# A recurrent network on one core: turning columns are zeroed in a copy of the state, ahead of the product, instead of in the product

## The chip, the cores and the metric

The kernel runs on one core of a Trainium2 chip. The metric is the device time of one execution in microseconds (us). Engines are named as in the profile: PE is TensorE, PEld its weight loads, DVE is VectorE, ACT is ScalarE, POOL is GpSimd, SP is SyncE. A name with a q (DVEq, SPq) is the sequencer of an engine, which handles semaphore, register and branch instructions and issues DMAs.

## The reference: what is computed

A gated recurrent unit over 512 histories of up to 256 items. The history tensor is 512 x 256 item numbers, the lengths are 512 numbers from 0 to 255, the embedding has 64 columns and the state has 128.

```
g = sigmoid([x_t, h] @ gate_kernel + gate_bias);  r, u = split(g)
c = tanh([x_t, r * h] @ cand_kernel + cand_bias)
h_new = u * h + (1 - u) * c
h = where(t < seq_lens, h_new, h)
```

The output is the last state of each history, 512 x 128.

## The kernel before, in words

**Lanes, columns and turns.** The state is held transposed: 128 partitions of the state by 128 columns of histories. There are two lanes, 0 and 1, each one tile `h[lane]` of 128 x 128 in float32. The 512 histories are sorted by length. Each column of a lane first runs one of the 256 longer histories and, when that has ended, a second, shorter one. The moment at which a column changes over is its turn. Turns lie only on boundaries of a quad (four steps). The DRAM table `turn_dram` has one row for each quad, with a 1 for each column that turns there and 0 elsewhere, as int32. SP loads the row of the coming quad, spread over all partitions, into the tile `turn_now`. A column whose histories have ended is held by a large bias row (`bias_rows`, loaded from `ended_dram`), so that its update gate is 1.

**What a turn does.** Two things are needed when columns turn. `put_away` (L832) copies the finished state into `first_final[lane]` under the mask `turn_now`. `drop` (L837) zeroes the turning columns, so that the second history starts from zero. It does so in `kept`, the product u * h of the turning step, under the same mask and from a tile of zeros. Both are predicated copies of 128 x 128.

**Step, half, quad, double.** A step runs on both lanes. A half is two steps, for which the products with the items (`x_side`, L460, L462, L464) are made together; `half(j, ...)` has j = 0 for the first half of a quad and j = 1 for the second. A double is two quads, thus eight steps, and is the body of the loops. There are 32 doubles and four steps ahead of them. Lane 1 holds the less long of the longer histories and begins to turn first. VectorE's program has the body in four kinds: turns in no lane, in lane 1 only, in both lanes (one double), in lane 0 only. The argument `turning` tells which. Within a kind, every quad has its turn instructions, whatever the row holds.

**Operations of one step on one lane.** Each engine works in a fixed order written out by hand:

- TensorE: `reset` (RC<-h) and `update` (U<-h), both of w_h with h; `candidate` (RC<-rh); all at L479.
- ScalarE: r_gate (L575), u_gate (L579), cand (L583), one activation each.
- VectorE: `reset` makes rh = r_gate * h (L818); `keep` makes kept = u_gate * h (L823); `blend` makes fresh = (u_gate - 1) * cand (L842); `new_state` makes h = kept - fresh (L847).

For each step VectorE's `half` runs: reset(0), blend(1), new_state(1), keep(0), blend(0), new_state(0), reset(1), then `low_part` if it is the first step, keep(1), and `low_part` if it is the second. `low_part` (L766, x_parts) takes the rest of the items that the rounded part left over; one works on partitions 0 to 63 of its inputs and one on partitions 64 to 127. Lane 1 thus runs about half a step behind lane 0. TensorE's `half` opens each half's tail with two transposes of items (xT, L452).

**Where a turn stands before.** In the second step of a quad's second half, `put_away` and `drop` of lane 0 and `put_away` of lane 1 stand between keep(0) and blend(0). The `drop` of lane 1 stands at the opening of the next half, between reset(0) and blend(1). Ahead of each stand standalone semaphore instructions on the sequencer of VectorE (L831, L836, L859, L866): a wait for the row, and a wait for the state or the product.

**SP's queue.** In each quad SP waits for `s_fresh[1]` (the first blend of lane 1 in the next quad has ended, so that the row is free), loads the next row of `turn_now` (L284, 128 KB), and then waits twice for `s_xu` to load the `bias_rows` of a half (L289).

Of the kernel before, what the change touches and what calls it, by code (L numbers as in the profile page):

```python
# [29 lines left out]
P = 128  # L30
LANES = 2
# [6 lines left out]
def gru_kernel(nc, item_his, seq_lens, embedding, gate_kernel, gate_bias, cand_kernel, cand_bias, out):  # L38
# [26 lines left out]
    with ctx:  # L65
# [80 lines left out]
        kept = [sb(f"kept{l}", [P, P], F32) for l in range(LANES)]  # L146
        cand = [sb(f"cand{l}", [P, P], F32) for l in range(LANES)]
# [62 lines left out]
        s_rh = [sem(f"rh_ready{l}") for l in range(LANES)]  # L210
        s_kept = [sem(f"kept_ready{l}") for l in range(LANES)]
# [38 lines left out]
        def _(sp):  # L250
# [62 lines left out]
            with sp.Fori(0, m) as d:  # L313
                for e in range(2):
                    quad = 2 * d + 1 + e
                    sp.wait_ge(s_fresh[1], 8 * d + 4 * e + 5)
                    sp.sem_inc(s_sp_seen, 1)
                    sp.wait_ge(s_turn, 32 * d + 16 * e + 16)
                    sp.sem_inc(s_sp_seen, 1)
                    load_turn(quad + 1)  # L320
                    for j in range(2):
                        k = 4 * d + 2 + 2 * e + j
                        sp.wait_ge(s_xu, k + 1)
                        sp.sem_inc(s_sp_seen, 1)
                        load_ended(j, 8 * d + 4 * e + 2 * j + 8)
# [312 lines left out]
        def _(dve):  # L638
# [190 lines left out]
            def put_away(lane, s):  # L829
                dve.wait_ge(s_h[lane], s + 1)  # L830
# [3 lines left out]
            def drop(lane, count):  # L834
                dve.wait_ge(s_kept[lane], count)
                dve.sem_inc(s_turn_seen, 1)  # L836
                return nc.vector.copy_predicated(kept[lane][:, :], turn_now[:, lane, :], zeros[:, :])  # L837
# [12 lines left out]
            def half(j, s, turning, last_of_1, row_before, row_after):  # L850

                for step in range(HALF_STEPS):
                    now = s + step
                    begins = row_before is not None and step == 0
                    ends = row_after is not None and step == HALF_STEPS - 1
                    reset(0, now)
                    if begins and 1 in turning:
                        dve.wait_ge(s_turn, row_before)
                        dve.sem_inc(s_turn_seen, 1)  # L859
                        drop(1, now + 1)  # L860
                    blend(1, now + 1)
                    new_state(1, now + 1)
                    keep(0, now)
                    if ends and turning:
                        dve.wait_ge(s_turn, row_after)
                        dve.sem_inc(s_turn_seen, 1)  # L866
                    if ends and 0 in turning:
                        put_away(0, now)
                        drop(0, now + 1)
                    if ends and 1 in turning:  # L870
                        put_away(1, now)
                    blend(0, now + 1)
                    new_state(0, now + 1)
                    reset(1, now)
                    if step == 0:
                        dve.wait_ge(s_hi[0], now + 1)
                        low_part(j, 0)
                    keep(1, now)
                    if ends and last_of_1:
                        drop(1, now + 2)  # L880
# [4 lines left out]
            def double(d, turning, last_of_1=False):  # L885

                for i in range(RING):
                    quad_row_landed = 32 * d + 16 * (i // 2)
                    half(i % 2, 8 * d + 2 * i + 4, turning, last_of_1 and i == RING - 1,
                         quad_row_landed + 16 if i % 2 == 0 else None, quad_row_landed + 32 if i % 2 == 1 else None)  # L890

            half(0, 0, (0, 1), False, None, None)
            half(1, HALF_STEPS, (0, 1), False, None, 16)
# [6 lines left out]
            double(lane_0_begins, (0, 1), last_of_1=True)  # L900
# [33 lines left out]
```

## Time and profile before

| what | value |
|---|---|
| median of 3 runs | 808.57 us (808.0 to 808.73) |
| profiled execution, its own time | 808.48 us |
| its span in the profile | 806.7 us |
| PE busy | 748.3 us, 93% of the span |
| DVE busy | 717.4 us, 89% |
| ACT busy | 500.2 us, 62% |
| POOL busy | 551.8 us, 68% |
| granted TensorE clock in the span's slices | full (9 or more tenths in all 40) |

The profiled execution takes 1.8 us more than its span, which lies around it. Busy shares count the length of each instruction; successive instructions of one engine may overlap, so that the distance from start to start is shorter than the length. The timeline lists the instructions of an engine in order of time, with the start in us from the beginning of the span, the length, and the line. Semaphore and register instructions of a sequencer are not in the timeline; they show as distance between others.

### The profile page before, as it was taken

The numbers are of one execution on the slowest core, as the hardware profiler recorded it, in microseconds if no ns is written. First come the engines' busy times: TensorE is split into PE (matmuls) and PEld (weight loads), VectorE is DVE, ScalarE is ACT, GpSimd is POOL, SyncE is SP. The second block draws the span as 40 slices with busy tenths as digits, with TensorE's granted clock in tenths as the row PEclk, the third lists the DMA queues.
The fourth block names the chain that finished last, engine by engine and source line by source line (L and its number), as shares of the span: only waits on it lengthen the run. The fifth ranks groups of instructions, "written<-read, shape, count | busy, mean of one in ns | idle before, by whom it ended". The sixth has DMA issues, their size and how long they took to land.

```text
span 806.7 us, 20351 instructions
## 1 busy us (share of the span) xinstructions
PE 748.3 (93%) x5794; PEld 670.1 (83%) x5794; DVE 717.4 (89%) x2534; ACT 500.2 (62%) x1835; POOL 551.8 (68%) x692
## 2 busy tenths in 40 slices
PE   1079999999999999999999999999999999999998
PEld 0069978999989999999888888888888888888887
DVE  7889988999988999999899999999999999999996
ACT  1136656666666666666666666666666666666664
POOL 6757776777777777777677767676667676776740
PEclk9999999999999999999999999999999999999999
DMA  2654897444888647668657333533335353443320
GB/s 85 76 26 39 29 38 39 37 37 31 35 35 36 35 34 36 36 38 29 37 34 38 30 33 38 35 30 36 36 31 35 34 37 34 31 36 35 31 27 21
DMA packets 31271, 29.21 MB, mean 36 GB/s; under 512 B 11290, under 2 KB 22556, under 8 KB 31260
## 3 DMA queue, kind: packets, MB, share of 16 engines
q0 software_dynamic: 17088, 17.86, 48.2%
q1 hardware_dynamic: 14172, 11.23, 4.5%
q8 instruction: 3, 0.05, 0.0%
q14 instruction: 8, 0.07, 0.0%
HBM read 27.67 MB, written 1.38 MB: 36 GB/s over the span
## 4 chain that ended last, share of the span: by engine, by line
PE 75%; DVE 8%; ACT 6%; DMA 5%; issue 4%; POOL 1%; SPq 0%; DVEq 0%; POOLq 0%
PE RC L479 31%; PE U L479 11%; PE RC L460 7%; PE RC L464 6%; PE RC L462 6%; DMA bias_rows<-ended_dram 4%; PE xT L452 3%; PE U L464 3%; PE U L460 3%; PE U L462 3%; ACT x_parts L570 2%; DVE h L847 2%; ACT u_gate L579 1%; ACT r_gate L575 1%; DVE fresh L842 1%
## 5 line engine op out<-in xcount | busy, mean ns | idle before, releaser
L389 POOL DMA_INDIRECT x_raw<-in_L_rec_embedding_dram,item_now x528 | 509.0, 964 | 212.0 <-issue 162.8
L575 ACT ACTIVATE r_gate<-RC 128x128 f32<-128x128 f32 x521 | 144.8, 278 | 191.9 <-PE RC L479 191.9
L479 PE MATMUL RC<-rh,w_h 128*128 128x128 f32 x1040 | 228.3, 301 | 5.0 <-DVE rh L818 4.8
L479 PE MATMUL RC<-h,w_h 128*128 128x128 f32 x1042 | 217.1, 290 | 9.5 <-DVE h L847 7.6
L479 PE MATMUL U<-h,w_h 128*128 128x128 f32 x1040 | 201.6, 276 | 0.0
L460 PE MATMUL RC<-x_parts,w_x_hi 128*128 128x256 f32 x523 | 191.6, 366 | 4.4 <-DMA bias_rows<-ended_dram 4.2
L479 PEld LDWEIGHTS RC<-h,w_h 128*128 128x128 f32 x1042 | 161.1, 194 | 23.6 <-DVE h L847 19.4
L479 PEld LDWEIGHTS RC<-rh,w_h 128*128 128x128 f32 x1040 | 156.0, 189 | 27.2 <-DVE rh L818 7.0
L579 ACT ACTIVATE u_gate<-U 128x128 f32<-128x128 f32 x520 | 143.4, 276 | 49.7 <-PE U L479 46.5
L847 DVE TENSOR_TENSOR h<-kept,fresh 128x128 f32<-128x128 f32 x521 | 153.3, 294 | 17.9
L818 DVE TENSOR_TENSOR rh<-r_gate,h 128x128 f32<-128x128 f32 x520 | 153.5, 295 | 13.5 <-ACT r_gate L575 9.1
L823 DVE TENSOR_TENSOR kept<-u_gate,h 128x128 f32<-128x128 f32 x520 | 151.8, 292 | 14.2 <-ACT u_gate L579 0.7
L842 DVE SCALAR_TENSOR_TENSOR fresh<-u_gate,cand 128x128 f32<-128x128 f32 x521 | 152.0, 292 | 12.2 <-ACT cand L583 2.2
L479 PEld LDWEIGHTS U<-h,w_h 128*128 128x128 f32 x1040 | 160.4, 194 | 0.0
L583 ACT ACTIVATE cand<-RC 128x128 f32<-128x128 f32 x520 | 144.6, 278 | 19.6 <-PE RC L479 7.7
L464 PE MATMUL RC<-bias_rows,bias_w 128*128 128x256 bf16 x523 | 148.5, 284 | 0.0
L462 PE MATMUL RC<-x_parts,w_x_lo 128*128 128x256 f32 x523 | 146.2, 280 | 0.0
L766 DVE TENSOR_TENSOR x_parts<-xT,x_parts 64x256 fp32r<-64x256 f32 x264 | 111.4, 422 | 15.0 <-ACT x_parts L570 2.2
L570 ACT CAST x_parts<-xT 64x256 fp32r<-64x256 f32 x264 | 96.9, 367 | 20.7 <-PE xT L452 17.5
L460 PEld LDWEIGHTS RC<-x_parts,w_x_hi 128*128 128x128 f32 x523 | 100.9, 193 | 9.5 <-DMA bias_rows<-ended_dram 5.5
L462 PEld LDWEIGHTS RC<-x_parts,w_x_lo 128*128 128x128 f32 x523 | 101.0, 193 | 0.0
L460 PE MATMUL U<-x_parts,w_x_hi 128*128 128x256 f32 x261 | 95.3, 365 | 0.0
(120 smaller groups left out, 533.3 us busy)
## 6 DMA issues: line engine op xcount, KB each, us to landing
x_raw<-in_L_rec_embedding_dram,item_now POOLq DMA_INDIRECT x528
turn_now<-turn_dram SPq DMA_DIRECT2D x65, 128.0 KB
bias_rows<-ended_dram SPq DMA_DIRECT2D x132, 1.0 KB
ranked<-sorted_dram SPq DMA_DIRECT2D x1, 516.0 KB, 3.6
records<-in_r_item_his_dram SPq DMA_DIRECT2D x1, 512.0 KB, 5.0
ended_dram<-ended SPq DMA_DIRECT2D x5, 64.0 KB, 5.6
len_row_i<-in_r_seq_lens_dram SPq DMA_DIRECT2D x1, 256.0 KB, 3.3
turn_dram<-turns SPq DMA_DIRECT2D x2, 128.0 KB, 4.6
```

Of the source, the lines that this page charges most:

```text
L389: pool.indirect_dma_start(x_raw[b][:, c, :], None, embedding[:, :], bass.IndirectOffsetOnAxis(item_now[b][:, c:c + 1], 0)).then_inc(s_x[b] ...
L460: nc.tensor.matmul(out_cols, w_x_hi[:, w], operand, start=start, stop=False, skip_group_check=True)
L462: nc.tensor.matmul(out_cols, w_x_lo[:, w], operand, start=False, stop=False, skip_group_check=True)
L464: return nc.tensor.matmul(out_cols, bias_w[:, w], bias_rows[j][:, pair(lane)], start=False, stop=False, skip_group_check=True)
L479: return nc.tensor.matmul(out_cols, w_h[:, w], operand, start=False, stop=True, skip_group_check=True)
L575: nc.scalar.activation(r_gate[lane][:, :], RC[lane][j][:, r_col(step)], ACT.Sigmoid).then_inc(s_r[lane], 1)
L579: nc.scalar.activation(u_gate[lane][:, :], U[lane][:, r_col(step)], ACT.Sigmoid).then_inc(s_u[lane], 1)
L583: nc.scalar.activation(cand[lane][:, :], RC[lane][j][:, c_col(step)], ACT.Tanh).then_inc(s_c[lane], 1)
L818: nc.vector.tensor_tensor(rh[lane][:, :], r_gate[lane][:, :], h[lane][:, :], ALU.mult).then_inc(s_rh[lane], 1)
L823: nc.vector.tensor_tensor(kept[lane][:, :], u_gate[lane][:, :], h[lane][:, :], ALU.mult).then_inc(s_kept[lane], 1)
L842: nc.vector.scalar_tensor_tensor(fresh[lane][:, :], u_gate[lane][:, :], 1.0, cand[lane][:, :], ALU.subtract, ALU.mult).then_inc(s_fresh[la ...
L847: nc.vector.tensor_tensor(h[lane][:, :], kept[lane][:, :], fresh[lane][:, :], ALU.subtract).then_inc(s_h[lane], 1)
```

## The change

Turning columns are no longer zeroed in `kept`. A new tile `staying[lane]` takes the state with the turning columns set to zero (`stay`, one scalar_tensor_tensor: (turn_now == 0) * h), before the turning step's update gate is needed. `keep_staying` then makes kept = u_gate * staying in place of `keep`. For lane 0 `stay` stands in the first step of the second half, ahead of `low_part`; for lane 1 between keep(0) and blend(0) of the second step. `put_away` of lane 0 moves ahead of keep(0); `put_away` of lane 1 moves between blend(0) and new_state(0). The wait for the row moves to the first step of the second half. Because the semaphore `s_staying` counts for each quad, a lane that does not turn in this kind of double gets a semaphore increment per quad instead. SP waits for the last keep of lane 1 instead of its next blend before it loads the next row. 

```
-                    sp.wait_ge(s_fresh[1], 8 * d + 4 * e + 5)
+                    sp.wait_ge(s_kept[1], 8 * d + 4 * e + 5)
...
-            def drop(lane, count):
-                dve.wait_ge(s_kept[lane], count)
+            def stay(lane, count):
+
+                dve.wait_ge(s_h[lane], count)
                 dve.sem_inc(s_turn_seen, 1)
-                return nc.vector.copy_predicated(kept[lane][:, :], turn_now[:, lane, :], zeros[:, :])
+                nc.vector.scalar_tensor_tensor(staying[lane][:, :], turn_now[:, lane, :], 0.0, h[lane][:, :],
+                                               ALU.is_equal, ALU.mult).then_inc(s_staying[lane], QUAD_STEPS)
+
+            def keep_staying(lane, s):
+                dve.wait_ge(s_staying[lane], s + 1)
+                dve.sem_inc(s_turn_seen, 1)
+                dve.wait_ge(s_u[lane], s + 1)
+                nc.vector.tensor_tensor(kept[lane][:, :], u_gate[lane][:, :], staying[lane][:, :],
+                                        ALU.mult).then_inc(s_kept[lane], 1)
...
-            def half(j, s, turning, last_of_1, row_before, row_after):
+            def half(j, s, turning, row_landed):
 
                 for step in range(HALF_STEPS):
                     now = s + step
-                    begins = row_before is not None and step == 0
-                    ends = row_after is not None and step == HALF_STEPS - 1
+                    turns_0 = j == 1 and 0 in turning
+                    turns_1 = j == 1 and 1 in turning
                     reset(0, now)
-                    if begins and 1 in turning:
-                        dve.wait_ge(s_turn, row_before)
-                        dve.sem_inc(s_turn_seen, 1)
-                        drop(1, now + 1)
                     blend(1, now + 1)
                     new_state(1, now + 1)
-                    keep(0, now)
-                    if ends and turning:
-                        dve.wait_ge(s_turn, row_after)
-                        dve.sem_inc(s_turn_seen, 1)
-                    if ends and 0 in turning:
-                        put_away(0, now)
-                        drop(0, now + 1)
-                    if ends and 1 in turning:
-                        put_away(1, now)
+                    if step == 1 and turns_0:
+                        put_away(0, now + 1)
+                        keep_staying(0, now)
+                    else:
+                        keep(0, now)
+                    if step == 1 and turns_1:
+                        stay(1, now + 1)
                     blend(0, now + 1)
+                    if step == 1 and turns_1:
+                        put_away(1, now + 1)
                     new_state(0, now + 1)
                     reset(1, now)
+                    if step == 0 and j == 1 and turning:
+                        dve.wait_ge(s_turn, row_landed)
+                        dve.sem_inc(s_turn_seen, 1)
+                    if step == 0 and turns_0:
+                        stay(0, now + 2)
                     if step == 0:
                         dve.wait_ge(s_hi[0], now + 1)
                         low_part(j, 0)
-                    keep(1, now)
-                    if ends and last_of_1:
-                        drop(1, now + 2)
+                    if step == 1 and turns_1:
+                        keep_staying(1, now)
+                    else:
+                        keep(1, now)
+                    if step == 1 and j == 1:
+                        for lane in range(LANES):
+                            if lane not in turning:
+                                dve.sem_inc(s_staying[lane], QUAD_STEPS)
                     if step == 1:
                         dve.wait_ge(s_hi[1], now + 1)
                         low_part(j, 1).then_inc(s_lo, 2)
```

## Rows read from the trace of the kernel before

**Rows 1.** Busy time and count of each engine, from the page.

```profile
PE 748.3 (93%) x5794; PEld 670.1 (83%) x5794; DVE 717.4 (89%) x2534; ACT 500.2 (62%) x1835; POOL 551.8 (68%) x692
```

**Rows 2.** Windows, three runs of doubles: length, then busy time (instructions) per engine.

```profile
404.58:567.05 162.47, 160.77 (x1234) 142.51 (x1233) 147.62 (x533) 106.00 (x392) 114.92 (x141) 1.00 0.45 34
567.05:591.16 24.11, 22.89 (x178) 20.35 (x177) 21.76 (x81) 15.19 (x56) 16.98 (x21) 1.00 0.40 33
591.16:777.08 185.92, 180.44 (x1410) 161.92 (x1409) 169.87 (x609) 121.43 (x448) 129.98 (x161) 1.00 0.40 34
```

**Rows 3.** Windows of two single halves, ordinary and with a turn of lane 1.

```profile
497.52:503.08 5.57, 5.57 (x46) 5.07 (x45) 4.92 (x19) 3.82 (x14) 3.89 (x5) 1.00 0.36 45
503.08:509.09 6.01, 5.88 (x46) 5.11 (x45) 5.61 (x21) 3.78 (x14) 4.31 (x7) 1.00 0.39 23
```

**Rows 4.** The chain in order of time, 497 to 510 us: start, us, what.

```profile
505.87 0.31 DVE first_final L832
```

**Rows 5.** VectorE timeline of an ordinary half: start, length, engine, line, operation.

```profile
499.97 0.29 DVE L823 TENSOR_TENSOR kept<-u_gate,h 128x128 f32<-128x128 f32 x1
500.23 0.29 DVE L842 SCALAR_TENSOR_TENSOR fresh<-u_gate,cand 128x128 f32<-128x128 f32 x1
500.56 0.29 DVE L847 TENSOR_TENSOR h<-kept,fresh 128x128 f32<-128x128 f32 x1
500.82 0.29 DVE L818 TENSOR_TENSOR rh<-r_gate,h 128x128 f32<-128x128 f32 x1
501.04 0.29 DVE L823 TENSOR_TENSOR kept<-u_gate,h 128x128 f32<-128x128 f32 x1
501.37 0.43 DVE L766 TENSOR_TENSOR x_parts<-xT,x_parts 64x256 fp32r<-64x256 f32 x1
501.83 0.29 DVE L818 TENSOR_TENSOR rh<-r_gate,h 128x128 f32<-128x128 f32 x1
```

**Rows 6.** VectorE timeline of a half in which lane 1 turns.

```profile
503.59 0.29 DVE L818 TENSOR_TENSOR rh<-r_gate,h 128x128 f32<-128x128 f32 x1
503.96 0.42 DVE L766 TENSOR_TENSOR x_parts<-xT,x_parts 64x256 fp32r<-64x256 f32 x1
...
504.62 0.29 DVE L818 TENSOR_TENSOR rh<-r_gate,h 128x128 f32<-128x128 f32 x1
...
505.18 0.29 DVE L847 TENSOR_TENSOR h<-kept,fresh 128x128 f32<-128x128 f32 x1
505.54 0.29 DVE L823 TENSOR_TENSOR kept<-u_gate,h 128x128 f32<-128x128 f32 x1
505.87 0.31 DVE L832 COPY_PREDICATED first_final<-turn_now,h 128x128 f32<-128x128 int32 x1
506.08 0.28 DVE L842 SCALAR_TENSOR_TENSOR fresh<-u_gate,cand 128x128 f32<-128x128 f32 x1
506.40 0.29 DVE L847 TENSOR_TENSOR h<-kept,fresh 128x128 f32<-128x128 f32 x1
...
507.58 0.29 DVE L818 TENSOR_TENSOR rh<-r_gate,h 128x128 f32<-128x128 f32 x1
507.82 0.37 DVE L837 COPY_PREDICATED kept<-turn_now,zeros 128x128 f32<-128x128 int32 x1
508.11 0.28 DVE L842 SCALAR_TENSOR_TENSOR fresh<-u_gate,cand 128x128 f32<-128x128 f32 x1
```

**Rows 7.** TensorE timeline of the same stretch.

```profile
502.17 0.49 PE L479 MATMUL RC<-rh,w_h 128*128 128x128 f32 x2
...
507.93 0.49 PE L479 MATMUL RC<-rh,w_h 128*128 128x128 f32 x2
```

**Rows 8.** VectorE timeline at the start of a loop pass.

```profile
336.16 0.34 DVE L818 TENSOR_TENSOR rh<-r_gate,h 128x128 f32<-128x128 f32 x1
336.53 0.42 DVE L766 TENSOR_TENSOR x_parts<-xT,x_parts 64x256 fp32r<-64x256 f32 x1
```

**Rows 9.** Timeline of the DMA issues of SP.

```profile
508.78 0.34 SPq L284 DMA_DIRECT2D turn_now<-turn_dram  x1
```

More of the change, by code:

```diff
@@ L146, in gru_kernel @@
         kept = [sb(f"kept{l}", [P, P], F32) for l in range(LANES)]
+        staying = [sb(f"staying{l}", [P, P], F32) for l in range(LANES)]
         cand = [sb(f"cand{l}", [P, P], F32) for l in range(LANES)]
@@ L210, in gru_kernel @@
         s_rh = [sem(f"rh_ready{l}") for l in range(LANES)]
+        s_staying = [sem(f"staying_ready{l}") for l in range(LANES)]
         s_kept = [sem(f"kept_ready{l}") for l in range(LANES)]
@@ L824, in keep, with put_away @@
                                         ALU.mult).then_inc(s_kept[lane], 1)
-            def put_away(lane, s):
-                dve.wait_ge(s_h[lane], s + 1)
+            def put_away(lane, count):
+                dve.wait_ge(s_h[lane], count)
                 dve.sem_inc(s_turn_seen, 1)
                 nc.vector.copy_predicated(first_final[lane][:, :], turn_now[:, lane, :], h[lane][:, :])
-            def drop(lane, count):
-                dve.wait_ge(s_kept[lane], count)
+            def stay(lane, count):
+                dve.wait_ge(s_h[lane], count)
                 dve.sem_inc(s_turn_seen, 1)
-                return nc.vector.copy_predicated(kept[lane][:, :], turn_now[:, lane, :], zeros[:, :])
+                nc.vector.scalar_tensor_tensor(staying[lane][:, :], turn_now[:, lane, :], 0.0, h[lane][:, :],
[6 more added lines that the diff above has]
+                                        ALU.mult).then_inc(s_kept[lane], 1)
             def blend(lane, count):
@@ L883, in half, with double @@
                         low_part(j, 1).then_inc(s_lo, 2)
-            def double(d, turning, last_of_1=False):
+            def double(d, turning):
                 for i in range(RING):
[L888 to L893, printed above, removed]
+                    half(i % 2, 8 * d + 2 * i + 4, turning, 32 * d + 16 * (i // 2) + 32)
+            half(0, 0, (0, 1), None)
+            half(1, HALF_STEPS, (0, 1), 16)
             with dve.If(lane_1_begins > 0):
@@ L899, in _ @@
                     double(d, (1,))
-            double(lane_0_begins, (0, 1), last_of_1=True)
+            double(lane_0_begins, (0, 1))
             with dve.If(m > lane_0_begins + 1):
```

## The prediction, as it was made before the result

> **What bounds the kernel now.** I read the page's busy shares first: TensorE 93%, VectorE 89% [rows 1]. By length both look full, but successive VectorE instructions overlap: rh at 500.82 and kept at 501.04 start 0.22 us apart though each lasts 0.29, and only dependent ones (fresh, then h) stand 0.33 apart [rows 5]. So VectorE has some air, and what matters is where in its order something is put in. Next I cut the span at the item transposes, once per half. An ordinary half takes 5.57 us, a half in which lane 1 turns 6.01 [rows 3]. An ordinary double is then 4 x 5.57 = 22.28 us. Seven doubles with turns of lane 1 take 162.47 us, 23.21 each; the one with both lanes 24.11; eight with lane 0 185.92, 23.24 each [rows 2]. The counts of VectorE's instructions tell the kinds apart (533/7 = 76, 81, 609/8 = 76). With a first double of lane 1 and a last one of lane 0 outside these windows, turns cost 8 x 0.93 + 1.83 + 9 x 0.96 = 17.9 us of the run. That is all that the change can win: the other 14 doubles run at the ordinary pace, set by the round h, r_gate, rh, cand, fresh, h through three engines and TensorE's fixed order. The chain of work confirms the place: in the turning half it leaves TensorE and goes through the copy to first_final on VectorE [rows 4].
>
> **Why a turn costs that.** Lane 1: ordinary kept to h of lane 0 is 500.56 - 499.97 = 0.59 us [rows 5]; with put_away between them it is 506.40 - 505.54 = 0.86 [rows 6], 0.27 late. Then drop stands ahead of lane 1's blend: rh 507.58, drop 507.82, fresh 508.11 [rows 6], where fresh would have followed 0.22 behind rh: 0.31 more, most of which shows. Together 0.44 by rows 3. Three sequencer instructions (a register value and two waits) make kept to first_final 0.33 instead of 0.22; two make rh to drop 0.24 [rows 6]. So one costs about 0.11 us on the sequencer, and one alone behind a running operation is hidden in the 0.22.
>
> **The change, lane 1 (16 halves in doubles with lane 1 only).** Start from kept at 505.54 [rows 6]. staying at +0.22 (one wait, hidden) = 505.76; I take it as an ordinary three-operand operation, next start +0.22. fresh 505.98. put_away +0.22 = 506.20. Its successor comes 0.21 later (505.87 to 506.08), so h is at 506.41; it could have gone at +0.33 and loses 0.10. Before, h was at 506.40: nothing is won up to here, one copy before blend was replaced by one product before and one copy behind it. rh +0.22 = 506.63, kept 506.85, x_parts +0.32 to 0.33 = 507.17, rh +0.46 (501.37 to 501.83) = 507.63, where before had 507.58. But now no drop follows. TensorE takes rh 0.34 to 0.35 later (501.83 to 502.17, 507.58 to 507.93 [rows 5 to 7]): 507.98. From there an ordinary half has 503.08 - 502.17 = 0.91 to the next transposes [rows 3, 7], since fresh (507.85) and h (508.17) are in time: 508.89. Before it was 509.09 [rows 3]: 0.19 saved per half, 16 x 0.19 = 3.0 us.
>
> **Lane 0 (18 halves in doubles with lane 0 only).** stay moves into the first step, behind rh at 503.59 [rows 6]. There a row value, a wait for the row, perhaps another register value (count now + 2 is not used elsewhere in this step) and a wait for h stand ahead of it: 0.33 as before put_away, or 0.42, so 503.92 or 504.01. Then x_parts, which ordinarily starts at 503.96. Does it wait for all of staying, or only for a pitch? At a loop start rh ran until 336.50 and x_parts started at 336.53 [rows 8], and behind kept it comes at +0.32 though one wait would allow less [rows 5]; so I take the whole 0.29 plus 0.03: 504.24 or 504.33, which is 0.28 or 0.37 late. kept and rh follow as late: x_parts to rh was 504.62 - 503.96. TensorE already waits for that rh, so it is on the path. put_away now stands ahead of kept: h 505.18 becomes 505.46 or 505.55, first_final +0.22, kept +0.21 = 505.89 or 505.98, fresh +0.22 = 506.11 or 506.20 against 505.80 ordinarily (505.54 + 0.26). So 0.31 or 0.40 late in all, of which I count 0.29 to 0.39 at the next transposes, against 0.48 before (0.96 / 2). Saving 0.19 or 0.10, mean 0.145; 18 x 0.145 = 2.6 us.
>
> A rule of the Trainium skill bears on this step. VectorE: DVE Perf Modes, section Two Vector instructions with no wait between them, says that an instruction whose inputs or output start in another quadrant of partitions than those of the one before is held until all earlier ones have ended. x_parts is such a one (it writes from partition 64), staying is not. Rows 8 agree; by the opposite reading lane 0 would save 0.10 more per half.
>
> **Both lanes (2 halves) and the head (1 half).** With lane 0's lateness at kept (0.35 to 0.44), then staying 0.22, fresh 0.22, first_final 0.22, h 0.21: h is 0.63 to 0.72 late and the half costs about 0.62 against 1.83 / 2 = 0.92. Saving 2 x 0.3 = 0.6. The head's turning half has no drop of lane 1 before; it loses about 0.1.
>
> **What is added elsewhere.** In the 14 doubles without turns, 28 halves get two semaphore increments between kept and x_parts. With the wait already there that makes three standalone instructions, 0.33 to 0.35, where x_parts is held to +0.32 anyway: 0.03 each, 0.8 us. In halves with one turning lane it is two, 0.24, hidden under the 0.32. If x_parts could start sooner than its hold, that cover would be gone. The wait for the row moves 2 us earlier (to behind rh at 503.59), hidden there for lane 1 by ScalarE's part of the items, since x_parts waits until 503.96 anyhow. The row is asked for earlier too: SP issued it at 508.78 [rows 9], 0.96 after the drop at 507.82; on the last keep of lane 1 (a start before x_parts at 507.13, so about 506.8, plus 0.29 and the same 0.37 of SP) it is some 1.3 us earlier. Behind it in SP's queue stand the two loads of bias_rows, whose own wait comes later, so they go at the same time or up to 0.3 earlier. No wait changes sign; I count 0.
>
> **Sum.** 3.0 + 2.6 + 0.6 - 0.1 - 0.8 = 5.3 us of the profiled execution's 808.48 (span 806.7 and 1.8 around it), which lies 0.1 under the median 808.57. Forecast 803.2 us.
>
> **The rivals.**
> 1. Forecast, 801 to 805: chance 0.65.
> 2. No change, 808.5: a turn keeps its two extra VectorE operations, 40 staying for 40 drops, and only the number counts. For it: VectorE's 89%. Against: rows 5 and 6, where a copy in one place costs 0.27 and the same operations elsewhere fall into waits. The Trainium skill's page VectorE: DVE Perf Modes, section Rules for kernel authors, says to minimise the count of operations, not of semaphores; this would be its result. 0.06.
> 3. Slower: the semaphore increments show in full. x_parts at +0.32 might be the sequencer's own time and not a hold; then 28 x 0.22 + 34 x 0.11 = 9.9 us (34: the halves with one turning lane) against 3.0 + 2.6 + 0.6 - 0.1 = 6.1: 812.3. It turns the sign from 60% of the increments showing. Against: rows 8. 0.09.
> 4. staying is dearer. No row shows this operation on an int32 mask. Nearest are fresh, same kind on float32 (0.29, pitch 0.22 where nothing depends), and the masked copies (0.30 to 0.37). If it held its neighbours it would cost 0.1 more on lane 1 and a little on lane 0: 16 x 0.1 to 0.2, about 2.5 us less saved, 806. I take fresh's value, for it has the same number of operands. Below nothing it cannot be, since it must be issued. 0.12.
> 5. More is won: x_parts is not held by staying, and no second register value. Lane 0 then saves 0.29 per half, 2.6 us more: 800.5. 0.08.
>
> **How the numbers follow.** About 0.2% (1.6 us) is what a measurement of this kernel can tell from no change. Rivals 1, 4 and 5 are faster: 0.85, a little of rival 4 falling within 0.2%, so faster 0.84, same 0.07, slower 0.09. The range from 800.0 to 807.2 holds rivals 1 and 4 and part of 5, 0.82 together; its ends are the two unknown costs, the hold of x_parts and the price of staying.
>
> **What the profile after would show.** Windows: doubles without turns 22.28 to 22.35; with lane 1 about 22.8; with lane 0 about 23.0. Timeline, lane 1: staying 0.22 behind kept, h 0.87 behind kept, and fresh of lane 1 0.22 behind rh in the next half. Lane 0: x_parts 0.32 behind staying, 0.28 to 0.37 later than ordinary. No copy on `kept`. Wrong would be: x_parts more than 0.36 behind kept in doubles without turns (rival 3), staying's successor 0.32 behind it on lane 1 (rival 4), turning doubles still at 23.2 (rival 2), or a wait of VectorE for turn_now's landing, which I exclude.

## The result, and the profile after

The changed kernel takes 801.1 us (median of 4 runs, 800.17 to 801.47), the kernel before 808.65 us (4 runs, 808.0 to 809.03). The ratio is 0.9906, 95% interval 0.9889 to 0.9923: 7.5 us or 0.9% faster. The forecast was 803.2 with a range from 800.0 to 807.2.

The page of the profile after (its span is 799.4 us), busy times and counts; [rows 1] are those of before:

```profile
PE 744.4 (93%) x5794; PEld 669.7 (84%) x5794; DVE 712.9 (89%) x2534; ACT 501.2 (63%) x1835; POOL 552.2 (69%) x692
```

VectorE has the same 2534 instructions, yet the span is 7.3 us shorter (806.7 before). No operation was saved; what changed is where they stand.

The windows of the profile after, cut at the same places as [rows 2]. First the 14 doubles without turns, then seven with lane 1, the one with both lanes, and eight with lane 0. Columns: window, length, busy time (instructions) of PE, PEld, DVE, ACT and POOL, granted clock, DMA share, GB/s:

```profile
63.19:381.19 318.00, 314.11 (x2466) 284.52 (x2465) 285.66 (x1009) 213.20 (x784) 232.09 (x287) 1.00 0.69 35
403.93:562.50 158.57, 157.56 (x1234) 141.57 (x1233) 145.53 (x533) 106.18 (x392) 114.46 (x140) 1.00 0.50 35
562.50:585.79 23.29, 22.66 (x178) 20.20 (x177) 21.44 (x81) 15.18 (x56) 16.64 (x21) 1.00 0.45 34
585.79:769.90 184.10, 180.43 (x1410) 162.33 (x1409) 168.81 (x609) 121.94 (x448) 131.53 (x161) 1.00 0.44 34
```

The whole span, by such windows of both profiles (the gain is before less after):

| stretch | before | after | gain |
|---|---|---|---|
| head, up to the first double | 62.71 | 63.19 | -0.49 |
| 14 doubles, no turns | 317.82 | 318.00 | -0.19 |
| first double of lane 1 | 24.06 | 22.74 | 1.32 |
| seven doubles, lane 1 | 162.47 | 158.57 | 3.90 |
| one double, both lanes | 24.11 | 23.29 | 0.83 |
| eight doubles, lane 0 | 185.92 | 184.10 | 1.82 |
| rest | 29.60 | 29.51 | 0.09 |

By single halves (medians): an ordinary one 5.57 us as before; one in which lane 1 turns 5.77 (before 6.03); lane 0, 5.92 (6.06); both, 6.08 (6.49). The windows also hold some halves that a wait for a DMA has stretched, so the gains of the table are not just the medians' gains times their number.

VectorE's timeline after, half in which lane 1 turns, from the turning step of lane 0 to the opening of the next half. It answers to [rows 6]. Columns: start, length, engine, line, operation:

```profile
502.54 0.29 DVE L825 TENSOR_TENSOR kept<-u_gate,h 128x128 f32<-128x128 f32 x1
502.75 0.29 DVE L841 SCALAR_TENSOR_TENSOR staying<-turn_now,h 128x128 f32<-128x128 int32 x1
502.95 0.28 DVE L854 SCALAR_TENSOR_TENSOR fresh<-u_gate,cand 128x128 f32<-128x128 f32 x1
503.15 0.30 DVE L835 COPY_PREDICATED first_final<-turn_now,h 128x128 f32<-128x128 int32 x1
503.36 0.28 DVE L859 TENSOR_TENSOR h<-kept,fresh 128x128 f32<-128x128 f32 x1
503.56 0.29 DVE L820 TENSOR_TENSOR rh<-r_gate,h 128x128 f32<-128x128 f32 x1
503.76 0.29 DVE L848 TENSOR_TENSOR kept<-u_gate,staying 128x128 f32<-128x128 f32 x1
504.08 0.43 DVE L768 TENSOR_TENSOR x_parts<-xT,x_parts 64x256 fp32r<-64x256 f32 x1
504.54 0.35 DVE L820 TENSOR_TENSOR rh<-r_gate,h 128x128 f32<-128x128 f32 x1
504.81 0.28 DVE L854 SCALAR_TENSOR_TENSOR fresh<-u_gate,cand 128x128 f32<-128x128 f32 x1
```

Kept 502.54, then staying, fresh, first_final and h at 0.21, 0.20, 0.20 and 0.21: queued independent instructions start every 0.20 to 0.21 us, whatever their kind. h is 0.82 behind kept (0.86 before, 0.59 in an ordinary half). The last fresh of the listing follows rh by 0.27 with no drop between them, where it was 0.53 before.

The same view, a half in which lane 0 turns, from its first step on:

```profile
661.06 0.29 DVE L820 TENSOR_TENSOR rh<-r_gate,h 128x128 f32<-128x128 f32 x1
661.48 0.29 DVE L841 SCALAR_TENSOR_TENSOR staying<-turn_now,h 128x128 f32<-128x128 int32 x1
661.80 0.42 DVE L768 TENSOR_TENSOR x_parts<-xT,x_parts 64x256 fp32r<-64x256 f32 x1
662.23 0.29 DVE L825 TENSOR_TENSOR kept<-u_gate,h 128x128 f32<-128x128 f32 x1
...
663.17 0.30 DVE L835 COPY_PREDICATED first_final<-turn_now,h 128x128 f32<-128x128 int32 x1
663.37 0.29 DVE L848 TENSOR_TENSOR kept<-u_gate,staying 128x128 f32<-128x128 f32 x1
663.61 0.29 DVE L854 SCALAR_TENSOR_TENSOR fresh<-u_gate,cand 128x128 f32<-128x128 f32 x1
663.94 0.29 DVE L859 TENSOR_TENSOR h<-kept,fresh 128x128 f32<-128x128 f32 x1
```

staying starts 0.42 behind rh, behind four register and semaphore instructions; it is the dearer of the two cases that the prediction left open. It ends at 661.77 and x_parts starts at 661.80: x_parts was held until the end of staying. It stands 0.74 behind rh, where it ordinarily stands 0.37 behind it ([rows 6], 503.59 to 503.96). In the second step the copy stands ahead of the new keep.

A double without turns, where the two increments are new ahead of x_parts:

```profile
278.07 0.29 DVE L825 TENSOR_TENSOR kept<-u_gate,h 128x128 f32<-128x128 f32 x1
278.39 0.42 DVE L768 TENSOR_TENSOR x_parts<-xT,x_parts 64x256 fp32r<-64x256 f32 x1
```

x_parts is 0.32 behind kept, just as in [rows 5] (0.33).

SP's timeline, the issue of the turn row; it answers to [rows 9]:

```profile
504.44 0.34 SPq L286 DMA_DIRECT2D turn_now<-turn_dram  x1
```

It comes 0.10 before the rh that opens the next half (504.54). Before it came 1.20 behind that rh (508.78 against 507.58). The row is thus asked for 1.3 us earlier, and the `bias_rows` load that follows in SP's queue goes out 1.6 us behind it instead of 0.67.

### The profile page after: what moved, and what is told of

Read it like the earlier page. It is cut to its first block, busy times and chain, and to the rows that moved or that the text cites. A ratio compares the mean times of both kernels' runs of the same rounds, so it can differ in the third digit from the quotient of the medians.

```text
span 799.4 us, 20453 instructions
## 1 busy us (share of the span) xinstructions
PE 744.4 (93%) x5794; PEld 669.7 (84%) x5794; DVE 712.9 (89%) x2534; ACT 501.2 (63%) x1835; POOL 552.2 (69%) x692
## 4 chain that ended last, share of the span: by engine, by line
PE 77%; DVE 10%; DMA 5%; ACT 3%; issue 3%; POOL 1%; DVEq 0%; SPq 0%; POOLq 0%
PE RC L481 32%; PE U L481 12%; PE RC L462 7%; PE RC L466 7%; PE RC L464 6%; DMA bias_rows<-ended_dram 4%; PE U L466 3%; PE U L462 3%; PE U L464 3%; PE xT L454 3%; DVE fresh L854 2%; DVE h L859 1%; DVE x_parts L768 1%; ACT cand L585 1%; DVE staying L841 1%
## 5 line engine op out<-in xcount | busy, mean ns | idle before, releaser
L825 DVE TENSOR_TENSOR kept<-u_gate,h 128x128 f32<-128x128 f32 x480 | 140.6, 293 | 13.6 <-ACT u_gate L581 0.6
```

The source lines that it names most:

```text
L825: nc.vector.tensor_tensor(kept[lane][:, :], u_gate[lane][:, :], h[lane][:, :], ALU.mult).then_inc(s_kept[lane], 1)
```

## The experiments

All edits are to the changed kernel, except where it is said. Each experiment's kernel before ran on the same chip. Medians in us.

**e1_late_row** gives SP its old wait for the row back.

```
-                    sp.wait_ge(s_kept[1], 8 * d + 4 * e + 5)
+                    sp.wait_ge(s_fresh[1], 8 * d + 4 * e + 5)
```

> The changed kernel with one part undone: SP waits for the next blend of lane 1 again before it loads the next turn row. If the gain is all in VectorE's order (my theory), the time stays at 801 us and the doubles keep 22.30, 22.66 and 22.98 us. If the earlier row load gave part of the gain, by keeping clear of the bias rows, the time rises by 1 to 2 us and TensorE's waits for bias_rows grow from 3.9 us.

Measured: 802.54 against 808.28, ratio 0.9924 (0.9907 to 0.9941), where the change has 0.9906. Turning halves are those of the changed kernel (5.77 and 5.92). The second part of the expectation came only half true: the time rose, but TensorE's waits for `bias_rows` stayed at 3.9 us (60 to 790 us), and those of its weight loads rose from 3.9 to 5.2. Of the 1.6 us between the two spans, 0.66 lies in the head, where the granted clock rose to full 1.0 us later (54.0 against 53.0), and 1.0 in the eight doubles with lane 1. Alone e1 left open whether the early load is worth anything, so it was repeated (e11 below).

**e2_copy_ahead** puts the copy of lane 1 ahead of lane 0's blend, directly behind stay.

```
                     if step == 1 and turns_1:
                         stay(1, now + 1)
+                        put_away(1, now + 1)
                     blend(0, now + 1)
-                    if step == 1 and turns_1:
-                        put_away(1, now + 1)
```

> The changed kernel, but the put_away of lane 1 stands ahead of lane 0's blend, directly behind staying, instead of in the gap between blend and new_state. Placement theory: both extra operations are then paid at a pitch of 0.20 us, kept to h becomes 3 x 0.20 + 0.33 = 0.93 to 0.94 us instead of 0.815, so 0.12 us more for each of the 19 halves in which lane 1 turns, 2.3 us in all, 803.4. If only the number of operations counts, the time stays at 801.1.

Measured: 803.32 against 808.28, ratio 0.994 (0.9923 to 0.9956). VectorE's timeline of e2, the turning step:

```profile
503.38 0.29 DVE L825 TENSOR_TENSOR kept<-u_gate,h 128x128 f32<-128x128 f32 x1
503.58 0.28 DVE L841 SCALAR_TENSOR_TENSOR staying<-turn_now,h 128x128 f32<-128x128 int32 x1
503.79 0.29 DVE L835 COPY_PREDICATED first_final<-turn_now,h 128x128 f32<-128x128 int32 x1
503.99 0.28 DVE L854 SCALAR_TENSOR_TENSOR fresh<-u_gate,cand 128x128 f32<-128x128 f32 x1
504.31 0.29 DVE L859 TENSOR_TENSOR h<-kept,fresh 128x128 f32<-128x128 f32 x1
```

h is 0.93 behind kept, not 0.82. The wait from fresh to h is 0.32, and in e2 nothing fills it. The half takes 5.85 instead of 5.77. So the place of the copy, in the gap between fresh and the h that depends on it, is worth 0.09 us per half, a third of lane 1's gain of 0.26.

**e3_stay_in_gap** moves the stay of lane 0 out of the first step, into the gap between lane 1's fresh and h in the second.

```
                     blend(1, now + 1)
+                    if step == 1 and turns_0:
+                        stay(0, now + 1)
                     new_state(1, now + 1)
...
-                    if step == 0 and turns_0:
-                        stay(0, now + 2)
```

> The changed kernel, but the stay of lane 0 stands in the second step, between lane 1's blend and new_state, instead of ahead of x_parts in the first step. Placement theory: x_parts is no longer late, h of lane 1 is 0.10 late (TensorE has 0.13 to spare for it), then first_final and kept 0.20 each; fresh about 0.12 late. A half with a turn of lane 0 costs 0.12 instead of 0.35 over the ordinary 5.567, so 0.23 x 21 = 4.8 us less, about 796.3. If the stay costs the same wherever it stands, 801.1. If its semaphore makes keep_staying wait (0.29 and a wait on the sequencer), 798 to 800.

Measured: 795.21 against 808.28, ratio 0.984 (0.9823 to 0.9856): 13 us below the kernel before and the fastest of all. VectorE's timeline of e3, second step of a half with lane 0, then the window of its eight doubles with lane 0 (columns as above):

```profile
647.56 0.29 DVE L854 SCALAR_TENSOR_TENSOR fresh<-u_gate,cand 128x128 f32<-128x128 f32 x1
647.77 0.29 DVE L841 SCALAR_TENSOR_TENSOR staying<-turn_now,h 128x128 f32<-128x128 int32 x1
647.98 0.28 DVE L859 TENSOR_TENSOR h<-kept,fresh 128x128 f32<-128x128 f32 x1
```

```profile
584.11:763.28 179.17, 179.16 (x1410) 162.79 (x1409) 165.35 (x609) 121.40 (x448) 129.76 (x160) 1.00 0.51 35
```

staying stands between fresh and the h that depends on it. From fresh to h it is 0.42, of which 0.33 would pass without staying. The half takes 5.62, 0.05 above an ordinary one, against 5.92 in the changed kernel. Eight doubles take 4.9 us less.

**e4_stay_behind** leaves stay in the first step but moves it behind x_parts.

```
-                    if step == 0 and turns_0:
-                        stay(0, now + 2)
                     if step == 0:
                         dve.wait_ge(s_hi[0], now + 1)
                         low_part(j, 0)
+                    if step == 0 and turns_0:
+                        stay(0, now + 2)
```

> The changed kernel, but the stay of lane 0 stands directly behind x_parts in the first step, not ahead of it. This takes away the waiting of x_parts for the end of staying. Placement theory with the hold: rh of the second step is late by one pitch and not by 0.37, so about 0.21 to 0.24, and a half with a turn of lane 0 costs about 0.20 instead of 0.35: 0.15 x 21 = 3.1 us less, 798. If the hold is paid at either place (staying then waits for the end of x_parts as kept does), still one pitch; if the lateness came from the register and wait instructions and not from the hold, no change, 801.1.

Measured: 796.92 against 808.28, ratio 0.9856 (0.984 to 0.9873). Timeline of VectorE in e4, first step, and the window of eight doubles:

```profile
660.78 0.42 DVE L768 TENSOR_TENSOR x_parts<-xT,x_parts 64x256 fp32r<-64x256 f32 x1
661.21 0.29 DVE L841 SCALAR_TENSOR_TENSOR staying<-turn_now,h 128x128 f32<-128x128 int32 x1
661.42 0.28 DVE L825 TENSOR_TENSOR kept<-u_gate,h 128x128 f32<-128x128 f32 x1
```

```profile
586.23:767.42 181.20, 180.38 (x1410) 162.22 (x1409) 166.66 (x610) 121.79 (x448) 131.70 (x160) 1.00 0.48 35
```

The instruction behind x_parts starts 0.43 behind it, at its end, whether that is staying (e4) or kept (the changed kernel). So staying adds only its pitch of 0.21 (the distance from its start to the next start), and its semaphore instructions pass while x_parts runs. Ahead of x_parts it added 0.42 + 0.32, less the 0.37 by which x_parts stands behind rh anyway [rows 6, 8]: 0.37. The difference is 0.16, and the half takes 5.74, 0.18 less than with stay ahead. Both costs that the prediction charged there, semaphore instructions and hold, were real, and avoidable.

**e5_lane1_part** undoes lane 0's part: keep, put_away and drop in the old order, with lane 1 as changed and the wait for the row in the first step. Lane 0 then needs no increment of `s_staying`, so doubles without turns have one increment per quad and not two.

```
+                    keep(0, now)
                     if step == 1 and turns_0:
                         put_away(0, now + 1)
-                        keep_staying(0, now)
-                    else:
-                        keep(0, now)
+                        drop(0, now + 1)
...
-                    if step == 0 and turns_0:
-                        stay(0, now + 2)
...
-                            if lane not in turning:
+                            if lane not in turning and lane == 1:
```

> Lane 1's part of the change alone: lane 0 has put_away and drop between keep and blend again, as before. By stages of the changed kernel's trace: halves with a turn of lane 1 stay at 5.767 us, halves with a turn of lane 0 go from 5.92 back to 6.06, so 0.14 x 19 = 2.7 us more than the changed kernel, 803.9. If lane 0's new place gave no gain (a rival: what stay costs ahead of x_parts eats it), 801.

Measured: 800.03 against 808.90, ratio 0.9886 (0.987 to 0.9903). Lower than expected, and no slower than the whole change. First the kernel before, kept and the copy in a turning step of lane 0:

```profile
645.63 0.29 DVE L823 TENSOR_TENSOR kept<-u_gate,h 128x128 f32<-128x128 f32 x1
645.96 0.31 DVE L832 COPY_PREDICATED first_final<-turn_now,h 128x128 f32<-128x128 int32 x1
```

Then VectorE's timeline of e5, turning step of lane 0, and the window of eight doubles with lane 0:

```profile
651.28 0.29 DVE L825 TENSOR_TENSOR kept<-u_gate,h 128x128 f32<-128x128 f32 x1
651.49 0.30 DVE L835 COPY_PREDICATED first_final<-turn_now,h 128x128 f32<-128x128 int32 x1
651.72 0.31 DVE L840 COPY_PREDICATED kept<-turn_now,zeros 128x128 f32<-128x128 int32 x1
```

```profile
585.96:769.42 183.46, 179.69 (x1410) 161.84 (x1409) 168.47 (x609) 121.04 (x448) 130.77 (x161) 1.00 0.46 35
```

The old order, yet 5.90 per half, not 6.06. The copy stands 0.21 behind kept, where it stood 0.33 in the kernel before. Of what stood between them only the wait for the row has gone; e9 below tests that alone. Zeroing early gave lane 0 nothing: its eight doubles take 184.10 with it and 183.46 without.

**e6_no_turn_work** leaves out all work of a turn: finished states aren't copied, columns aren't zeroed, and there are no increments. The waits for the row stay.

```
-                    turns_0 = j == 1 and 0 in turning
-                    turns_1 = j == 1 and 1 in turning
+                    turns_0 = False
+                    turns_1 = False
```

> No put_away, stay or increments at all: the zeroing of turning columns and the copying of finished states are left out of the computation, the waits for the row stay. This is the floor. My theory counted 17.9 us of turns in the kernel before, so every half runs at 5.567 and the time is 808.5 - 17.9 = 790.6 us, a little more for the head. If turns cost more than their own halves show, it is under 789.

Measured: 791.21 against 808.90, ratio 0.9778 (0.9762 to 0.9794): 17.7 us for all turns, where the prediction counted 17.9 from the windows. It is the time with the turns' operations at no cost, with the waits for the row still paid; e3 stands 5 us above it by the ratios.

**e7_four_increments** adds two more increments per quad in doubles without turns, ahead of x_parts, so four in all.

```
                             if lane not in turning:
                                 dve.sem_inc(s_staying[lane], QUAD_STEPS)
+                            if not turning:
+                                dve.sem_inc(s_turn_seen, 1)
```

> The changed kernel with four semaphore increments instead of two between kept and x_parts in the 28 halves without turns (three to five standalone instructions in a row). The trace of the changed kernel shows x_parts at +0.324 with one such instruction and with three. If that is a hold by kept's end which covers three of them, five take 5 x 0.11 = 0.56 and x_parts comes 0.22 to 0.24 later: halves without turns 5.79 instead of 5.567, 28 x 0.22 = 6.2 us more, 807.3. If increments cost nothing at any number, 801.1.

Measured: 803.63 against 808.90, ratio 0.9936 (0.9919 to 0.9952). VectorE's timeline of e7 at the place of the increments:

```profile
279.58 0.29 DVE L825 TENSOR_TENSOR kept<-u_gate,h 128x128 f32<-128x128 f32 x1
280.09 0.42 DVE L768 TENSOR_TENSOR x_parts<-xT,x_parts 64x256 fp32r<-64x256 f32 x1 [0.21 <-issue]
```

x_parts is 0.51 behind kept and the row gives "issue" as its release. With five standalone instructions ahead of it (four increments and the wait) it comes late; with three it does not. These halves take 0.18 more (5.75), and the 14 doubles 3.0 us more (321.03), about half of the 6.2 expected and less than 28 x 0.18 = 5.0. The other 2.0 us came out of the stretched halves: what the 14 doubles take beyond their halves' medians fell from 5.8 to 3.8 us, and TensorE's waits for `bias_rows` fell from 3.9 to 2.7 (60 to 790 us).

**e8_lane1_in_gaps** starts from e3 and does the same for lane 1: stay between fresh and h of lane 0, and the copy at the opening of the next half, between rh and lane 1's fresh. The row then is free later, so SP waits for the next h of lane 1. The edits at the borders between the kinds of doubles are not shown.

```
-                    sp.wait_ge(s_kept[1], 8 * d + 4 * e + 5)
+                    sp.wait_ge(s_h[1], 8 * d + 4 * e + 5)
...
                     reset(0, now)
+                    if step == 0 and j == 0 and row_landed is not None and 1 in turning:
+                        put_away(1, now)
                     blend(1, now + 1)
...
-                    if step == 1 and turns_1:
-                        stay(1, now + 1)
                     blend(0, now + 1)
                     if step == 1 and turns_1:
-                        put_away(1, now + 1)
+                        stay(1, now + 1)
                     new_state(0, now + 1)
```

> On top of the kernel with lane 0's stay in a gap (795.2): lane 1's stay moves into the gap between lane 0's blend and new_state, and its put_away to the next half, between reset of lane 0 and blend of lane 1; SP then waits for the first new state of lane 1 in the next quad before it loads the row. Placement theory: h of lane 0 is 0.07 to 0.10 late by stay; put_away makes h of lane 1 0.2 late, of which TensorE has 0.13 to spare. A half with a turn of lane 1 costs 0.10 to 0.17 over the ordinary one instead of 0.20: 0.5 to 1.9 us less, 793.3 to 794.7. If both costs add without cover, 0.30 per half, 797.

Measured: 800.17 against 808.90, ratio 0.989 (0.9872 to 0.9907): by the ratios 4 us worse than e3, and the expectation missed. VectorE's timeline of e8, the opening of the half behind a turn of lane 1:

```profile
510.46 0.29 DVE L820 TENSOR_TENSOR rh<-r_gate,h 128x128 f32<-128x128 f32 x1
510.68 0.35 DVE L835 COPY_PREDICATED first_final<-turn_now,h 128x128 f32<-128x128 int32 x1
510.94 0.28 DVE L854 SCALAR_TENSOR_TENSOR fresh<-u_gate,cand 128x128 f32<-128x128 f32 x1
```

Lane 1's halves are unchanged (5.77): the copy that left the gap came back as a delay at the next opening, where fresh stands 0.48 behind rh instead of 0.27. The loss lies in the 14 doubles without turns, 323.14 against 316.06 in e3 (318.00 in the changed kernel), in which nothing but the load of the row was changed. Waits of TensorE in e8, 60 to 380 us (sum in us, count, longest in us):

```profile
PE RC L462 <- DMA bias_rows<-ended_dram: 6.0, 5, 1.9
```

Three halves there took 9.2, 8.9 and 7.0 us. The granted clock was 0.50 for 3.4 us twice, from 118.1 and from 244.4 us. These falls are not the whole loss: two of e8's four runs had the same mean granted clock as e3's (0.996) and still took 799.3 us.

**e9_row_wait_alone** is the kernel before with one edit only: the wait for the row is moved from between keep(0) and the copy to the first step, behind reset(1).

```
-                    if ends and turning:
-                        dve.wait_ge(s_turn, row_after)
-                        dve.sem_inc(s_turn_seen, 1)
...
                     reset(1, now)
+                    if step == 0 and row_after is not None and turning:
+                        dve.wait_ge(s_turn, row_after)
+                        dve.sem_inc(s_turn_seen, 1)
```

> The kernel before with one edit: the wait for the turn row (a register value and a semaphore instruction) moves from between keep and put_away in the second step to behind reset of lane 1 in the first. put_away and drop stay as before. From the run with lane 1's part alone I now hold that this wait, and not the place of stay, gave lane 0 its gain: put_away then starts 0.21 behind kept instead of 0.33, so 0.10 to 0.12 less per turning half, up to 0.16 with what follows; lane 0's halves 5.90 instead of 6.06, lane 1's 5.91 instead of 6.03. 19 x 0.14 + 17 x 0.11 = 4.5 us less than before, 804. If the gain came from zeroing early, it stays at 808.5.

Measured: 812.39 (10 runs) against 815.88 on this slower chip (15 runs), ratio 0.9953 (0.9939 to 0.9967): 3.5 us, half of the change's gain. Timeline of VectorE, turning step of lane 1, then the window of eight doubles with lane 0:

```profile
500.27 0.29 DVE L823 TENSOR_TENSOR kept<-u_gate,h 128x128 f32<-128x128 f32 x1
500.48 0.30 DVE L832 COPY_PREDICATED first_final<-turn_now,h 128x128 f32<-128x128 int32 x1
...
501.00 0.29 DVE L847 TENSOR_TENSOR h<-kept,fresh 128x128 f32<-128x128 f32 x1
```

```profile
596.84:780.28 183.44, 179.68 (x1410) 161.75 (x1409) 168.47 (x609) 121.02 (x448) 130.15 (x161) 1.00 0.58 35
```

The copy is 0.21 behind kept (0.33 in [rows 6]) and h 0.73 (0.86). Lane 0's doubles take 183.44, the same as with e5 and less than with the whole change. Lane 1's halves take 5.86 and 6.00 by turns (6.01 and 6.04 before), 0.09 less on average and not the 0.12 expected: where the double ends, most of what h won is lost again at the opening behind it.

**e10_changed_again** and **e11_late_row_again** repeat the changed kernel and e1 side by side.

> The changed kernel once more, for the comparison with the late row on the same chip: 800.5 to 801.5.

> The changed kernel with the row loaded late (at the next blend of lane 1), once more with more rounds. The first time it was 1.4 us above the changed kernel, but all its stages without a DMA wait were equal. If the earlier row is worth something, it is again 1 us or more above the changed kernel of the same call; if it was chance, within 0.5.

Measured: e10 808.69 (807.47 to 809.7, 6 runs), ratio 0.9907 (0.9886 to 0.9928); e11 811.06 (810.0 to 811.99, 6 runs), ratio 0.9934 (0.9914 to 0.9954). On this chip e10's time is not the 801 expected, but its ratio is that of the first result (0.9906). The runs don't overlap: the early load is worth 2.4 us here, 1.4 by the first pair's ratios. Waits of TensorE for `bias_rows` in e10 and in e11, 60 to 790 us (sum, count, longest):

```profile
PE RC L462 <- DMA bias_rows<-ended_dram: 8.6, 10, 2.1
```

```profile
PE RC L462 <- DMA bias_rows<-ended_dram: 9.5, 9, 2.2
```

In both, halves without such a wait are equal. e11 is longer where they occur: 1.3 us in the doubles without turns, 0.7 in lane 1's first, 1.2 in the seven that follow. The profiled run of e11 has two clock falls in the doubles without turns (0.50 for 3.4 us from 120.6 and from 246.9 us), that of e10 none, so of this pair the 1.3 may be the falls. Over all six runs of each the mean granted clock is the same (0.994), so the falls do not explain the 2.4 us between the medians. The DMA packets show who is late: a `bias_rows` load is four packets of 256 bytes, and from the issue of the first load behind the row to the end of its packets it takes 3.41 us on average in e11 and 3.15 in e10 (2.98 in e1, 2.63 in the changed kernel). The second load of a quad, which isn't directly behind the row, takes 2.96 and 2.95 (2.51 and 2.44).

**e12_stay_in_gap_again** repeats e3 beside them.

> The fastest version so far, lane 0's stay between lane 1's blend and new_state, with more rounds for its interval: 795.2, ratio to the kernel before 0.983 to 0.985.

Measured: 805.73 against 815.88, ratio 0.9866 (0.9843 to 0.989). That misses the 0.983 to 0.985 expected, but all five runs are again below the six of e10 (807.3 at most against 807.47 at least). Two windows of its profile at one of three clock falls:

```profile
104.00:106.34 2.34, 0.46 (x4) 0.27 (x3) 1.12 (x4) 0.62 (x3) 1.97 (x3) 1.00 0.89 22
106.34:109.75 3.41, 3.41 (x17) 3.12 (x17) 1.25 (x5) 1.48 (x5) 2.62 (x4) 0.50 0.88 22
```

TensorE was busy for 0.46 of 2.34 us, waiting for `bias_rows`. Then its granted clock was 0.50 (1.2 GHz) for 3.4 us in which it was busy throughout, and afterwards 1.00 again. This is the slowest of the five runs, but the falls explain only part of that: the one run at a mean granted clock of 1.0, thus without a fall, took 804.96, 2.3 us less.

## Why the prediction was right, and where it was not

**The account of the gain.** From single halves: lane 1, 16 x 0.26 = 4.2 us (forecast 3.0); lane 0, 18 x 0.14 = 2.5 (2.6); both lanes, 2 x 0.41 = 0.8 (0.6); increments 14 x 0.026 = 0.4 lost (0.8), since only the 14 halves at the end of a loop pass grew, typically from 5.574 to 5.600; in e5, with one increment, they stand at 5.577. Head 0.5 lost (0.1). Together 6.6 of the span's 7.3. The other 0.7 is a balance. Lane 1's doubles gained 1.0 more than their medians say, for before they held a half of 6.88 us (at 386.1 us) with a wait for `bias_rows`, and after they hold none so long; the forecast had 0 for such waits. Lane 0's doubles gained 0.6 less, among other things because one half after took 6.18 and the last half of the run gained 0.04.

**What bounds the kernel: right.** All turns cost 17.7 us (e6) against 17.9 counted, and at the same number of VectorE's instructions the time falls from 808.3 to 795.2 (e3). One thing was passed over: the 14 doubles without turns do not run at the ordinary pace throughout. They take 317.82 us and not 14 x 22.28 = 311.9, and what lies between holds the waits on which the load of the row acts.

**Lane 1: right in its steps, a size was off.** staying was an ordinary instruction of 0.29, with nothing held behind it. The mis-sized term is the pitch, 0.20 and not 0.22: kept to h took 0.82, not 0.87, and kept to the rh that opens the next half 2.00, not 2.09. That covers the 0.07 per half that was missing (0.26 against 0.19; the prediction's own figures, 509.09 less 508.89, give 0.20). The step "nothing is won up to here" hid two effects that cancel. Taking the row's wait away from behind kept saves 0.13 (h at 0.73 instead of 0.86, e9), and the third operation costs 0.09 of it again (0.82).

**Lane 0: right sum, wrong reason.** The 0.145 forecast per half came out as 0.14, but as the mean of two cases, 0.19 and 0.10. The trace shows the dearer one (staying at +0.42), for which the prediction had 0.10. That the mean came out is luck; where the other 0.04 came from wasn't traced. And the prediction credited the gain to the balance between the early stay and the absent drop. e5 and e9 show 5.90 with the old order and without `staying` in lane 0. The whole gain, 0.16, is that of the wait for the row, and the new place of stay then lost 0.02. With stay behind x_parts the gain is 0.32 (e4), in the gap 0.44 (e3). The hold itself was as forecast: x_parts 0.29 + 0.03 behind staying. The Trainium skill, VectorE: DVE Perf Modes, section Two Vector instructions with no wait between them, lets an instruction whose output starts in another quadrant than the last one's wait for all earlier ones. The trace agrees with it from both sides: x_parts starts 0.03 behind staying's end, and in e4 it is staying that starts 0.43 behind x_parts, at the latter's end.

**The increments (rival 3): out, but near.** Three standalone instructions pass ahead of the held x_parts (it stays at 0.32), five do not (0.51). The mechanism exists and begins beyond three. In the 14 halves that lost 0.026, too, x_parts stands at 0.32; where they lose it isn't shown.

**Only the number counts (rival 2): out.** The count is 2534 before and after. The rule to minimise operations and not semaphores (the Trainium skill, VectorE: DVE Perf Modes, section Rules for kernel authors) doesn't tell enough at this place. Fewer operations do help (e6 has 80 fewer and is 17.7 us faster). But e7 adds nothing but increments and its 14 doubles take 3.0 us more, and e9 leaves every operation and moves one wait with its register instruction, for 3.5 us.

**staying dearer (rival 4) and more won on lane 0 (rival 5): both out.** staying took 0.29 and x_parts was held. That the time nevertheless came near to rival 5's 800.5 has other causes: the pitch and the row load.

**The load of the row: costed at nothing, measured at 1.4 to 2.4 us** (e1, e11). The failed step is "No wait changes sign; I count 0". The prediction looked at the row's own landing, for which nobody waits, and not at who else uses the DMAs just then. TensorE waits for the `bias_rows` behind it in the queue, and the first load behind the row lands 0.26 to 0.35 us sooner after its issue when the row went out early (e10 against e11, the changed kernel against e1). That the longer distance between the two loads is the cause is argued from this and from SP's timeline; no run varies the distance alone, and in the pair of profiles with e1 TensorE's own waits for `bias_rows` are equal (3.9).

**The head: 0.5 lost instead of 0.1.** The granted clock rose to full at 53.0 us, where it rose at 51.8 before. In other profiled runs it rose between 51.8 and 55.4; e7, whose head is that of the changed kernel, has 51.8 and a head of 62.78. So this part may be no effect of the change. It stays open. So does why e8's still later row costs 4 us when e1's costs 1.4 to 2.4. The clock falls can be only part of it (3.4 us at half speed lose at most 1.7 by an estimate, and the two runs of e8 at a mean clock of 0.996 are no faster than 799.3). They are not special to e8 either: e9, e11 and e12 had them too, and what brings them on wasn't tried.

## What to carry to other kernels

Where an engine's order is written by hand, price an instruction by its place and not by its length: the turn of lane 0 cost 0.05 us with its product in the gap between two dependent instructions (e3), 0.35 with it ahead of a held one. Price the standalone waits in the same way, and move one that is met early away from the instruction on which the next engine waits; it may be half of what a rewrite gives (e9). When a load is moved, look at the loads queued behind it, not only at its own landing.

## What the runs showed of the hardware

- Queued independent 128 x 128 instructions of VectorE, 0.28 to 0.30 long each, start every 0.20 to 0.21 us, with two or three operands, float32 or an int32 mask. A dependent one starts about 0.32 behind its producer.
- Standalone semaphore and register instructions of VectorE's sequencer start 0.10 to 0.12 apart (five in a row in e7). One behind a running instruction is covered; two more put the copy 0.33 instead of 0.21 behind kept (e9). Three ahead of the held x_parts leave it where it is; two more made it 0.19 later (e7).
- x_parts, which starts on other partitions than the instruction before it, starts only when that one has ended (0.03 behind it), and the next one starts only when x_parts has ended.
- After waits of TensorE for a DMA of 1.8 to 3.1 us its granted clock fell from 1.00 to 0.50 (2.4 to 1.2 GHz) for 3.4 us in e8 (twice), e9 (once), e11 (twice) and e12 (three times). In e10 a wait of 2.1 us was followed by no fall.
